# Values matmuls behind groups of three score pairs instead of two, and the copy of the accumulated output on ScalarE instead of VectorE

### What does this kernel compute?

```python
x = L0_attn_x                                   # (8, 1024, 128)
Q, K, V = split_heads(x @ q_w.T), split_heads(x @ k_w.T), split_heads(x @ v_w.T)
def body(carry, kv):                            # one block of 64 keys
    out, m, l = carry
    K_blk, V_blk = kv
    scores = jnp.einsum('bhqd,bhkd->bhqk', Q, K_blk) * SCALE
    M_ij = scores.max(axis=-1, keepdims=True)
    m_new = jnp.maximum(m, M_ij)
    corr = jnp.exp(m - m_new)
    exp_scores = jnp.exp(scores - m_new)
    chunk_sum = exp_scores.sum(axis=-1, keepdims=True)
    l_new = chunk_sum * corr + chunk_sum
    out_new = out * corr + jnp.einsum('bhqk,bhkd->bhqd', exp_scores, V_blk)
    return ((out_new, m_new, l_new), None)
...
x = _layernorm(x + attention); x = _layernorm(x + ffn); ...   # three more layers
```

### What was edited?

The order on TensorE is told by k. The max pair is split in its two halves, one beside each k, in the order as before. The halves of `values` come behind k = 2, 8, 11, 14, 17, 20, 23, 26, 29 and 31 (two halves behind even ones and 31, one behind the other odd ones), so that three pairs of matmuls stand between them, and six between k = 2 and 8. `prob` has three buffers instead of two, with the wait that goes with it. The copy of `acc` moves from VectorE to ScalarE, behind the exponential k = 2 of the next unit. The transpose of the maxima and the projections of the next batch stand behind k = 20 and k = 8, 17 and 29.

```diff
-        prob = sb("prob", [P, 2, G, CH])
+        prob = sb("prob", [P, 3, G, CH])
...
-        PIECE_TILES = (1, 3, 6)
+        TURN_AT, PIECE_AT = 20, (8, 17, 29)
+        VALUES_AT = {2: 2, 8: 2, 11: 1, 14: 2, 17: 1, 20: 2, 23: 1, 26: 2, 29: 1, 31: 2}
...
@@ vector
-            def copy_acc(unit):
-                dve.wait_ge(pv_done, unit * NT + NT)
-                wait(dve, o_kept, unit * (G * 16))
-                wait(dve, sums_kept, unit * 16)
-                dve.tensor_copy(oT[:, :], acc[:, :]).then_inc(acc_copied, 1)
...
-                        if i == 1 and not (first and u == 0):
-                            copy_acc(unit - 1)
@@ scalar
+            def copy_acc(unit):
+                act.wait_ge(pv_done, unit * NT + NT)
+                wait(act, o_kept, unit * (G * 16))
+                wait(act, sums_kept, unit * 16)
+                act.activation(oT[:, :], acc[:, :], ACT.Copy).then_inc(acc_copied, 1)
...
-                        wait(act, pv_done, tiles - 1)
+                        wait(act, pv_done, tiles - 2)
                         for h in range(G):
+                            k = tile * G + h
                             act.wait_ge(scored, b * (UNITS * NT * G) + ((u * NT + tile) * G + h + 1))
-                            act.activation(prob[:, tile % 2, h, :], bank_of(("s", unit, tile * G + h))[:, :], ACT.Exp,
+                            act.activation(prob[:, tiles % 3, h, :], bank_of(("s", unit, k))[:, :], ACT.Exp,
                                            scale=SCALE0).then_inc(exp_done, 1)
+                            if k == 2 and not (first and u == 0):
+                                copy_acc(unit - 1)
...
@@ tensor
-            def max_pair(n, unit, u, s):
+            def max_half(n, unit, u, s, e):
 
                 g, part = u % UNITS // 2, u % 2
                 pair, q, half = s // (2 * QT), s // 2 % QT, s % 2
-                if s == 0 and part == 0:
-                    pe.wait_ge(stack_loaded[g], n * 96 + 96)
-                wait(pe, max_taken, unit * TILES + (s - 1))
+                if e == 1:
+                    if s == 0 and part == 0:
+                        pe.wait_ge(stack_loaded[g], n * 96 + 96)
+                    wait(pe, max_taken, unit * TILES + (s - 1))
                 q0 = part * CH + q * P
+                rows = head_rows(2 * pair + e)
+                mm = pe.matmul(max_ps[half][:, e * CH:(e + 1) * CH], q_st[g][rows, pair, q0:q0 + P],
+                               k_st[g][rows, pair, half * CH:(half + 1) * CH], start=True, stop=True)
+                if e == 0:
+                    mm.then_inc(max_scored, 1)
...
-                        for half in range(2):
-                            score_tile(b, u, tile, 2 * half)
-                            ahead_max(half)
-                            score_tile(b, u, tile, 2 * half + 1)
-                            if tile != 1:
-                                values_before(half)
-                            elif half == 1:
-                                values_before(0)
-                                values_before(1)
...
+                    halves = [(unit - 1, u - 1, NT - 1, 0), (unit - 1, u - 1, NT - 1, 1)] if unit > 0 else []
+                    halves += [(unit, u, tile, half) for tile in range(NT - 1) for half in range(2)]
+                    for k in range(NT * G):
+                        ahead, s = 1 + (k // 2 + LEAD) // TILES, (k // 2 + LEAD) % TILES
+                        n = b + (u + ahead) // UNITS
+                        if k % 2 == 0:
+                            score_tile(b, u, k // G, k % G)
+                        if not (last and u + ahead >= UNITS):
+                            max_half(n, unit + ahead, u + ahead, s, 1 - k % 2)
+                        if k % 2 == 1:
+                            score_tile(b, u, k // G, k % G)
+                        if k == 2 and unit == 0:
+                            continue
+                        for _ in range(VALUES_AT.get(k, 0)):
+                            values(b, *halves.pop(0))
+                        if k == TURN_AT and not (last and u == UNITS - 1):
+                            turn_max(unit + 1)
+                        if k in PIECE_AT and not last:
...
```

More of the change, by code:

```diff
@@ L108, in ring_order @@
                     unit = b * UNITS + u
[L109 to L112, removed]
+                    for k in range(NT * G):
+                        yield ("s", unit, k)
+                        if k == TURN_AT and unit + 1 < B * UNITS:
                             yield ("n", unit + 1)
-                        if tile in PIECE_TILES and b + 1 < B:
-                            j = piece_of(b, u, PIECE_TILES.index(tile))
+                        if k in PIECE_AT and b + 1 < B:
+                            j = piece_of(b, u, PIECE_AT.index(k))
                             if j is not None:
@@ L393, in _ @@
             each_batch(dve, batch)
-            copy_acc(B * UNITS - 1)
         @block.scalar
@@ L426, in batch @@
                         tiles = b * (UNITS * NT) + (u * NT + tile)
-                        wait(act, pv_done, tiles - 1)
+                        wait(act, pv_done, tiles - 2)
                         for h in range(G):
+                            k = tile * G + h
                             act.wait_ge(scored, b * (UNITS * NT * G) + ((u * NT + tile) * G + h + 1))
-                            act.activation(prob[:, tile % 2, h, :], bank_of(("s", unit, tile * G + h))[:, :], ACT.Exp,
+                            act.activation(prob[:, tiles % 3, h, :], bank_of(("s", unit, k))[:, :], ACT.Exp,
                                            scale=SCALE0).then_inc(exp_done, 1)
-                        if tile == 4 and not (last and u == UNITS - 1):
-                            copy_max(unit + 1, u + 1)
+                            if k == 2 and not (first and u == 0):
+                                copy_acc(unit - 1)
+                            if k == TURN_AT and not (last and u == UNITS - 1):
+                                copy_max(unit + 1, u + 1)
+                            if k in PIECE_AT and not last:
+                                j = piece_of(b, u, PIECE_AT.index(k))
+                                if j is not None:
+                                    copy_piece(b + 1, j, bank_of(("p", b + 1, j))[:, :])
                         if tile == 7 and u == 1 and not first:
                             den.correct(act, b - 1)
[L436 to L439, removed]
             each_batch(act, batch)
+            copy_acc(B * UNITS - 1)
             mlp.copy_x1T(act, 0)
@@ L471, in project, with max_pair @@
                 mm.then_inc(projected, 1)
-            def max_pair(n, unit, u, s):
+            def max_half(n, unit, u, s, e):
                 g, part = u % UNITS // 2, u % 2
                 pair, q, half = s // (2 * QT), s // 2 % QT, s % 2
-                if s == 0 and part == 0:
-                    pe.wait_ge(stack_loaded[g], n * 96 + 96)
-                wait(pe, max_taken, unit * TILES + (s - 1))
+                if e == 1:
+                    if s == 0 and part == 0:
+                        pe.wait_ge(stack_loaded[g], n * 96 + 96)
+                    wait(pe, max_taken, unit * TILES + (s - 1))
                 q0 = part * CH + q * P
+                rows = head_rows(2 * pair + e)
[3 more added lines that the diff above has]
+                    mm.then_inc(max_scored, 1)
+            def max_pair(n, unit, u, s):
                 for e in (1, 0):
[L482 to L485, removed]
+                    max_half(n, unit, u, s, e)
             def score_tile(b, u, tile, h):
@@ L505, in values @@
                 for h in range(G):
-                    mm = pe.matmul(acc[32 * h:32 * h + 32, cols], v_pad[g % 2][:, tile, h, :], prob[:, tile % 2, h, cols],
+                    mm = pe.matmul(acc[32 * h:32 * h + 32, cols], v_pad[g % 2][:, tile, h, :], prob[:, (unit * NT + tile) % 3, h, cols],
                                    start=(tile == 0 and half == 0), stop=(tile == NT - 1 and half == 1), skip_group_check=True)
@@ L558, in batch @@
                             turn_max(unit + 1)
[L559 to L562, removed]
+                        if k in PIECE_AT and not last:
+                            j = piece_of(b, u, PIECE_AT.index(k))
+                            if j is not None:
+                                fill = ("p", b + 1, j)
@@ L563, in batch @@
                                 wait_bank(fill)
-                                project(b + 1, piece_of(b, u, i), bank_of(fill)[:, :])
-                        if last and u == UNITS - 1 and tile == 1:
+                                project(b + 1, j, bank_of(fill)[:, :])
+                        if last and u == UNITS - 1 and k == 8:
                             pe.wait_ge(loads[0][2], len(loads) * 16)
@@ L568, in batch @@
                             mlp.project(pe, 0)
-                        if last and u == UNITS - 1 and tile == 5:
```

(1 more changed line is left out.)

### Where does the old version spend its time?

The page is one execution under the profiler, slowest core; times in us unless marked ns, Lnnn a source line. Parts: engine busy times, 40 slices in busy tenths (PEclk is TensorE's granted clock), DMA queues, the critical chain, the costliest instruction groups (busy, mean ns, idle before and its releaser), DMA issues. The chain is left out here.

```text
span 2450.8 us, 44181 instructions
## 1 busy us (share of the span) xinstructions
PE 2366.0 (97%) x16910; PEld 1159.7 (47%) x16910; DVE 1803.5 (74%) x3037; ACT 1687.4 (69%) x3061; POOL 324.0 (13%) x513
## 2 busy tenths in 40 slices
PE   5999999999999999999999999999999999999985
PEld 2343343343343433433433345556666666666664
DVE  5899999999999999999999422454445555455465
ACT  1888888888888888888888734555555555555542
POOL 0100100101101001001000110212121212121121
PEclk6999999999999999999999999999999999999988
DMA  6322211312211212113010200000000000000000
GB/s 170 81 78 51 93 42 34 111 24 52 93 49 47 80 45 93 42 34 111 24 44 7 59 15 14 14 14 14 14 14 22 14 23 14 22 1 9 1 9 26
DMA packets 56978, 104.35 MB, mean 43 GB/s; under 512 B 8592, under 2 KB 33328, under 8 KB 54576
## 3 DMA queue, kind: packets, MB, share of 16 engines
q1 hardware_dynamic: 56768, 101.52, 14.4%
HBM read 56.90 MB, written 43.55 MB: 41 GB/s over the span
## 5 line engine op out<-in xcount | busy, mean ns | idle before, releaser
L430 ACT ACTIVATE prob<-pair 128x512 f32<-128x512 f32 x2048 | 1104.3, 596 | 165.2 <-PE pair L493 127.5
L483 PE MATMUL pair<-k_stack,q_stack 34*128 34x512 f32 x2048 | 729.7, 457 | 21.8 <-DMA q_stack<-z_scr 12.6
L493 PE MATMUL pair<-q_stack,k_stack 34*128 34x512 f32 x2048 | 749.1, 446 | 0.5 <-ACT prob L430 0.4
L340 DVE TENSOR_REDUCE blk_max<-pair 128x2 f32<-128x1024 f32 x512 | 626.0, 1223 | 52.4 <-PE pair L483 50.3
L506 PE MATMUL pair<-prob,v_pad 128*32 128x256 f32 x8192 | 641.7, 391 | 0.4 <-ACT prob L430 0.4
L343 DVE TENSOR_REDUCE blk_max<-pair 128x16 f32<-128x1024 f32 x512 | 625.4, 1221 | 1.5
L493 PEld LDWEIGHTS pair<-q_stack,k_stack 34*128 34x128 f32 x2048 | 314.8, 185 | 406.6 <-ACT prob L430 303.8
L506 PEld LDWEIGHTS pair<-prob,v_pad 128*32 128x32 f32 x8192 | 167.9, 108 | 345.6 <-ACT prob L430 266.5
L483 PEld LDWEIGHTS pair<-k_stack,q_stack 34*128 34x128 f32 x2048 | 290.6, 187 | 48.8 <-DVE blk_max L343 25.6
L1420 ACT ACTIVATE hid<-pair,w_g 128x512 f32<-128x512 f32 x128 | 87.3, 687 | 233.5 <-PE pair L1595 233.1
L1595 PE MATMUL pair<-hid,w_h 128*128 128x512 f32 x512 | 230.2, 593 | 0.7 <-ACT hid L1420 0.7
(11 more groups left out here) (190 smaller groups left out, 2329.5 us busy)
## 6 DMA issues: line engine op xcount, KB each, us to landing
q_stack<-q_scr SPq DMA_DIRECT2D x64, 256.0 KB
k_stack<-k_scr SPq DMA_DIRECT2D x64, 256.0 KB
q_scr<-X SPq DMA_DIRECT2D x7, 2048.0 KB, 6.9
k_scr<-X SPq DMA_DIRECT2D x14, 1024.0 KB, 10.5
X<-in_xT SPq DMA_DIRECT2D x8, 512.0 KB, 4.5
q_stack<-maxT SPq DMA_DIRECT2D x256, 4.0 KB
o_scr<-oT SPq DMA_DIRECT2D x256, 16.0 KB
inv<-r_scr SPq DMA_DIRECT2D x16, 256.0 KB, 3.3
```

The source lines that it names most:

```text
L340: dve.tensor_reduce(blk_max[:, u % 2, heads, q, 0], max_ps[half][:, :].rearrange("p (e k) -> p e k", e=2), AX_X, ALU.max).then_inc(max_tak ...
L430: act.activation(prob[:, tile % 2, h, :], bank_of(("s", unit, tile * G + h))[:, :], ACT.Exp, scale=SCALE0).then_inc(exp_done, 1)
L483: mm = pe.matmul(max_ps[half][:, e * CH:(e + 1) * CH], q_st[g][rows, pair, q0:q0 + P], k_st[g][rows, pair, half * CH:(half + 1) * CH], sta ...
L493: pe.matmul(bank_of(fill)[:, :], k_st[g][rows, h // 2, tile * P:(tile + 1) * P], q_st[g][rows, h // 2, part * CH:(part + 1) * CH], start=T ...
```

### How long did it take before?

| | |
|---|---|
| time, median of 3 runs | 2453.61 us (2452.45 to 2454.79) |
| the profiled execution: time, span | 2452.68 us, 2450.8 us |
| mean granted TensorE clock | 0.982 |
| TensorE busy, of the span | 2366.0 us, 97% |
| VectorE busy | 1803.5 us, 74% |
| ScalarE busy | 1687.4 us, 69% |
| stretch 400 to 800 us (attention): TensorE, VectorE, ScalarE busy | 399.35, 383.75, 339.58 us |
| `row_max`, once a unit: 61 of them | from 113.9 to 1368.2 us of the span |

### What was expected?

TensorE was taken to bound the attention, busy 399 of 400 us. Its saving and the added waits were to take a unit from 20.9 to about 23 us, about +135 us over 64 units: 2590 us, range 2500 to 2635.

### Did it help?

Slower: a run takes 18.4% more time than it did.

The kernel after takes 2907.6 us (median of 4 runs, 2897.68 to 2948.85) against 2454.2 us: the ratio is 1.1835, 95% interval 1.1811 to 1.1858. A ratio here uses fast runs alone, which leaves out a run over 1.5% above the fastest of its kernel, as 2948.85 us is. The profiled execution has a span of 2895.8 us, 445.0 us more than before. The prediction said slower, by 135 us; the change costs more than three times that.

What follows compares the result with a forecast made beforehand.

Steps and rivals of the forecast that it cites:

- The direction: Whole kernel: slower, chance 0.84, against 0.13 for faster and 0.03 for within 0.2%.
- the first mechanism: Attention: a max pair cut by two halves of values chains two reductions; six k take 4.17 us against 3.69.
- that term: Added waits in the attention: +1.4 us a unit in groups of six k, +0.7 us over the unit's edge.
- The chain: Six k with three max pairs: 0.43 + 1.14 + 1.22 + 0.05 + 0.33 + 1.00 = 4.17 us, three times a unit.
- The row maxima: With the transpose and projections, within 0.4 us a unit for what they add to or hide in the waits.
- the 14 tiles over the edge of a unit: The 14 k from 27 over the unit's edge to 8: 9.5 us against 8.8, +0.7 us.
- The step that failed: TensorE's matmuls in the attention: priced at about 0.33 us a pair and 0.57 us a half of values, no clock term.
- The saving: TensorE in the attention: ten places of values instead of fifteen save 5 x 0.14 = 0.7 us a unit.

### Why was the prediction wrong?

The forecast was 2590 us, within 2500 to 2635; measured are 2907.6 us. The main cause of the measured outcome: the new order of matmuls makes TensorE wait for VectorE's reductions, 210 to 237 us in 64 units, and both these waits and a stretch of six pairs of 34-row matmuls without values between them make the granted TensorE clock fall from its upper to its lower level, which costs the rest of the 445 us, 208 to 235. With reductions that read half of the keys and with the sixteen halves of values spread over eleven places, so that nowhere six pairs follow each other, it took 2422.9 us at a clock of 0.984. With the short reductions alone (the stretch left in) it took 2723.5 us, and with the spread values alone (the waits left in) 2773.3 us, each the faster of two runs, at 0.85 and 0.87.

- **The direction and the first mechanism were right.** The prediction said that a max pair cut by two halves of values closes a chain through two reductions, so that six score tiles take 4.17 us instead of 3.69. The trace after shows 4.37. With all places moved by one score tile, so that no pair is cut by two halves, six tiles took 3.71 us.
- **The size of that term was too small.** The prediction had 2.1 us a unit (64 units, 135 us). Measured at the full clock are 3.71 us (23.85 against 20.14) in a unit without projections and 2.6 us in one with three of them, some 210 us in all; with no loss by the clock that would make some 2665 us, above the stated range. Three pieces were short. The chain is 0.2 us longer each time it runs: a reduction starts 0.53 us behind its last max matmul and not 0.43, since that matmul now stands first in its group, where it takes 0.50 us instead of 0.39, and a lone max matmul in front of values takes 0.43 us and not 0.33. The row maxima stand on VectorE in the middle of the chain and make the wait at the 21st score tile 0.87 us instead of 0.25; the prediction held them to be about even with what hides in the waits. And the 14 tiles over the edge of a unit take 9.87 us where 9.5 were reckoned, since two waits fall into them.
- **The step that failed is one that the prediction never took: it priced all matmuls at the full clock.** The stretch of 400 us before the change showed a clock of 1.00 with TensorE busy for 399.35 us of it. That was a property of that order of work and not a constant. The prediction foresaw about 0.7 us of idle time on VectorE in each chain (measured are 0.88) and never asked what the matching idle time on TensorE does to its clock. At the lower level a unit takes 33.71 us, and the term that stood at nothing came to 208 us or more.
- **The saving was real and small.** Ten returns to values instead of fifteen were to save 0.7 us of TensorE's time. With short reductions, no waits for VectorE and values in eleven places a unit took 19.79 us against 20.14, with 0.43 us of that a wait for an exponential. The Trainium skill, "TensorEngine Tiling (Array Packing)", section Key Properties, says that changing the tiling mode drains TensorE; the price of a return here, 0.14 us (0.57 us for one half against 0.43 for a second one behind it), agrees with that.
- **The copy on ScalarE is not the cause.** With it back on VectorE the kernel took 3098.9 us instead of 2907.6.

The Trainium skill, "TensorE: Matmul & The Clock Gate", Part 1, section What's actually happening, says that the clock follows how busy TensorE has been of late. This case agrees in part: filling the waits with small full-array matmuls, more work than before, raised the clock from 0.856 to 0.931 and made the kernel some 90 us faster. It does not agree where the profile's busy time stands for how busy TensorE is: with the short reductions alone TensorE was busy for all of 549 to 752 us and had the lower level throughout.

What stays open: which property of the stretch counts was not measured apart, and the clock also fell without either of the two. With everything moved by one score tile (2743.0 us) 4 of 12 falls stand where neither a wait nor six pairs are in front, and with the spread values alone 4 of 16 stand behind a wait of 0.40 us for an exponential. It also wasn't tried whether a finer spread would hold the clock with full reductions; no order with full reductions that was tried beat the kernel before.

### What carries over to other kernels?

When a change regroups matmuls on a kernel that TensorE bounds, look at the granted clock of the stretch as a term of the sum of its own: price the same unit at both levels and ask whether the new order makes TensorE wait, or gives it a run of matmuls on few rows only. In this kernel it paid to spread the values matmuls, which use all 128 rows, evenly (2723.5 us without, 2422.9 with, both with short reductions). And where one engine fills two buffers for another, check that no long piece of other work stands between the two halves of one buffer's filling: the consumer gets its input late and the producer waits for it afterwards.

### What did the runs show of the hardware?

- The granted clock fell without a long pause of TensorE: behind waits of 0.25 to 0.87 us in the kernel after, and, with short reductions, behind 2.7 us of twelve 34-row matmuls with one wait of 0.33 us. With everything moved by one score tile it also fell after 11 us in which TensorE was busy for 10.90 us. A wait of 0.43 us in each unit alone, with values spread evenly and short reductions, did not bring it down before the last unit of the attention.
- It stayed low for long. With halved reductions it was at 0.50 from 549 to 752 us, though TensorE was busy for all of it and the same order had held 1.00 from 147 to 524 us.
- At the lower level a unit without projections takes 32.5 to 34.4 us in every variant that has one, whatever its length at the full clock (20.2 to 24.4 us). The waits for VectorE vanish there (TensorE busy for 33.71 of 33.71 us in the kernel after), since a reduction takes 1.22 us at either level and TensorE gets slower: the low clock hides the faults of the order.
- A small wait can cost more by the clock than by itself: 0.57 us more a unit, by the copy on VectorE, cost 36 us in waits and 142 us more in the clock (350 against 208, in the profiled executions).
